# Five expert-sorted batches instead of six, idle TensorE products at both ends, orders placed anew

### What is the reference?

```python
x = _layernorm(x + _L0_attn_ref(x, L0_attn_Wq, L0_attn_Wkv, L0_attn_Wo, L0_attn_bo), axis=-1)
x = _layernorm(x + _L0_xattn_ref(ctx_768, x, mask_BxS2_bk0, ...), axis=-1)
x = _layernorm(x + _L0_ffn_ref(x, L0_ffn_gate_w, L0_ffn_expert_w), axis=-1)

def _L0_ffn_ref(x, gate_w, expert_w):
    logits = xf @ gate_w.T
    w, sel = jax.lax.top_k(logits, TOP_K)          # TOP_K = 2 of 8
    w = jax.nn.softmax(w, axis=1)
    w_full = w_full.at[jnp.arange(n)[:, None], sel].add(w)
    expert_out = jnp.einsum('nc,edc->ned', xf, expert_w)
    return jnp.einsum('ne,ned->nd', w_full, expert_out).reshape(Bb, Tt, C)
```

### What does the change do?

NS becomes 5. Batch 5 is not sorted any more but goes through its eight dense experts, as 6 and 7 do; there are 28 tiles in 14 pairs instead of 32 in 16, and sums for five batches. A new TensorE step, `idle`, multiplies a constant tile of ones, 128x128 by 128x512 in bf16, into bank Y, and nobody reads the result; 14 of them stand around the first projection and 30 behind the last cross-attention of batch 7. The order lists of all engines are written anew. The first and last lines of the lists and all of the rest:

```diff
@@ -31,7 +31,7 @@
-NS = 6
+NS = 5
 REGION = NS * N + P
 TILES = NS * NT * 2 + E
 PAIRS = TILES // 2
@@ -70,248 +70,253 @@
 ORDER = {
     "PE": """
-        0.a_proj:K/A 0.b_ct/B 0.a_proj:V/C 0.a_proj:0/D 0.a_turn:K/E 0.a_proj:1/F 0.a_proj:2/G 0.a_turn:0/A
...
-        7.b_scores:0:0/E 7.b_scores:0:1/A 7.b_scores:0:2/B 6.c_expert:3/G 7.b_pv:0/D 6.c_expert:4/C 7.b_scores:1:0/F
-        7.b_scores:1:1/E 7.b_scores:1:2/A 6.c_expert:5/B 7.b_pv:1/G 6.c_expert:6/D 7.b_ot/F 6.c_expert:7/E 7.b_wo/C
-        7.c_x2t/A 7.c_gate/B 7.c_expert:0/G 7.c_expert:1/D 7.c_expert:2/F 7.c_expert:3/E 7.c_expert:4/C 7.c_expert:5/A
-        7.c_expert:6/B 7.c_expert:7/G
+        0.idle:0 0.idle:1 0.idle:2 0.idle:3 0.a_proj:K/A 0.idle:4 0.idle:5 0.idle:6 0.idle:7 0.idle:8 0.idle:9
+        0.idle:10 0.idle:11 0.idle:12 0.idle:13 0.a_proj:V/B 0.b_ct/C 0.a_proj:0/D 0.a_turn:K/E 0.a_proj:1/F
...
+        6.b_scores:1:2/C 0.s_turn:12/F 7.a_wo:3 6.b_pv:1/D 7.b_ct/E 0.s_mm:11/G 6.b_ot/A 0.s_turn:13/B 7.b_cproj/C
+        6.b_wo/F 0.s_mm:12/D 7.b_zt/E 5.c_expert:7/G 7.b_cturn/A 0.s_mm:13/B 6.c_x2t/F 7.b_proj:q/D 7.b_proj:k/C
+        6.c_gate/E 7.b_proj:v/G 6.c_expert:0/B 7.b_turn:q/A 6.c_expert:1/F 7.b_turn:k/E 6.c_expert:2/G 6.c_expert:3/D
+        7.b_maxc:0/C 7.b_maxc:1/B 6.c_expert:4/A 6.c_expert:5/F 7.b_max:0/G 7.b_max:1/E 7.b_max:2/C 7.b_max:3/B
+        6.c_expert:6/G 7.b_mrow/E 6.c_expert:7/C 7.b_scores:0:0/B 7.b_scores:0:1/D 7.b_scores:0:2/E 7.b_pv:0/A
+        7.b_scores:1:0/B 7.b_scores:1:1/D 7.b_scores:1:2/F 7.b_pv:1/E 7.b_ot/G 7.b_wo/C 7.idle:0 7.idle:1 7.idle:2
+        7.idle:3 7.idle:4 7.idle:5 7.idle:6 7.idle:7 7.idle:8 7.idle:9 7.idle:10 7.c_x2t/A 7.idle:11 7.idle:12
+        7.idle:13 7.idle:14 7.idle:15 7.idle:16 7.idle:17 7.idle:18 7.c_gate/B 7.idle:19 7.c_expert:0/D 7.c_expert:1/F
+        7.idle:20 7.idle:21 7.idle:22 7.idle:23 7.idle:24 7.idle:25 7.idle:26 7.c_expert:2/E 7.c_expert:3/G
+        7.c_expert:4/C 7.c_expert:5/A 7.c_expert:6/B 7.c_expert:7/D 7.idle:27 7.idle:28 7.idle:29
...
     "DVE": """
...
-        6.c_top 6.c_route 6.c_w 6.c_acc:0 6.c_acc:1 6.c_acc:2 6.c_acc:3 0.s_sum 7.b_div:0 0.s_st 6.c_acc:4 1.s_sum
-        6.c_acc:5 0.s_y 7.b_div:1 1.s_st 6.c_acc:6 7.b_otlo 6.c_acc:7 6.c_st 7.b_res 1.s_y 7.b_st 2.s_sum 7.b_x2
-        2.s_st 6.c_y 7.c_lo 3.s_sum 7.c_top 2.s_y 7.c_route 3.s_st 7.c_w 7.c_acc:0 3.s_y 7.c_acc:1 4.s_sum 7.c_acc:2
-        4.s_st 7.c_acc:3 7.c_acc:4 4.s_y 7.c_acc:5 5.s_sum 7.c_acc:6 5.s_st 7.c_acc:7 7.c_st 5.s_y 7.c_y
...
+        6.b_x2 5.c_acc:7 5.c_st 7.b_clo2 6.c_lo 5.c_y 7.b_ss:q 7.b_ss:k 6.c_top 7.b_xn:q 6.c_route 7.b_xn:k 6.c_w
+        6.c_acc:0 7.b_lo:q 6.c_acc:1 6.c_acc:2 7.b_lo:k 0.s_sum 7.b_mxc:0 0.s_st 7.b_mxc:1 7.b_mx:0 7.b_mx:1 7.b_mx:2
+        7.b_mx:3 6.c_acc:3 7.b_mb 0.s_y 1.s_sum 6.c_acc:4 1.s_st 6.c_acc:5 6.c_acc:6 6.c_acc:7 2.s_sum 7.b_div:0 1.s_y
+        6.c_st 2.s_st 7.b_div:1 6.c_y 2.s_y 7.b_otlo 3.s_sum 3.s_st 7.b_res 7.b_st 3.s_y 7.b_x2 4.s_sum 7.c_lo 4.s_st
+        7.c_top 4.s_y 7.c_route 7.c_w 7.c_acc:0 7.c_acc:1 7.c_acc:2 7.c_acc:3 7.c_acc:4 7.c_acc:5 7.c_acc:6 7.c_acc:7
+        7.c_st 7.c_y
...
@@ -372,7 +377,7 @@
         done = {name: sem(f"{name}_done") for name in sorted({step[0] for step in steps.count})
-                if name not in ("w_load", "a_row", *PAIRED)}
+                if name not in ("w_load", "a_row", "idle", *PAIRED)}
         landed = {name: [sem(f"{name}_landed{n}") for n in range(2)] for name in PAIRED}
         w_in = [sem(f"w_in{n}") for n in range(SLOTS)]
@@ -549,7 +554,7 @@
             return [t[:, it, :] for it in range(NT)]
-        fixed = [(half_neg[:], -0.5), (ones[:], 1.0), (val[:, :, :, DH:VW], 1.0)]
+        fixed = [(ones[:], 1.0), (half_neg[:], -0.5), (val[:, :, :, DH:VW], 1.0)]
         fixed += [(t[DH:DH + 1].bitcast(F32), 1.0) for t in (*k2, k2x)]
         fixed += [(k1x[:, :, N + NC_:N + NCP].bitcast(F32), 0.0)]
         fixed += [(t[DC2:P, 1, :].bitcast(F32), 0.0) for t in (c_hi, c_lo)]
@@ -690,6 +695,14 @@
                 if b == 0:
                     s = w_split(name, chunk, c0)
                     pe.wait_ge(done[s[0]], nth(*s))
+
+            def idle(b, n):
+
+                if b == 0:
+                    pe.wait_ge(fill_done, 1)
+                else:
+                    pe.wait_ge(done["a_res"], nth("a_res", b))
+                mm(bank["Y"][:, :], ones[:], ones[:].unsqueeze(1).to_broadcast([P, 4, P]), start=True, stop=True)
             def a_proj(b, u):
                 name, c0 = ("kv", {"K": 0, "V": HKV * DH}[u]) if u in ("K", "V") else ("q", u * G * DH)
@@ -960,7 +973,7 @@
                         ins_ = split_product(o[:, j * D:(j + 1) * D], l_hi, l_lo, r_hi, r_lo, k == 0, k == KC - 1)
                 ins_.then_inc(done["s_mm"], 1)
-            own = dict(c_count=c_count, s_turn=s_turn, s_mm=s_mm, a_proj=a_proj, a_turn=a_turn, a_max=a_max, a_mrow=a_mrow, a_scores=a_scores, a_pv=a_pv, a_ot=a_ot,
+            own = dict(idle=idle, c_count=c_count, s_turn=s_turn, s_mm=s_mm, a_proj=a_proj, a_turn=a_turn, a_max=a_max, a_mrow=a_mrow, a_scores=a_scores, a_pv=a_pv, a_ot=a_ot,
                        a_wo=a_wo, b_zt=b_zt, b_ct=b_ct, b_proj=b_proj, b_cproj=b_cproj, b_turn=b_turn, b_cturn=b_cturn,
                        b_max=b_max, b_maxc=b_maxc, b_mrow=b_mrow, b_scores=b_scores, b_pv=b_pv, b_ot=b_ot, b_wo=b_wo,
                        c_x2t=c_x2t, c_gate=c_gate, c_expert=c_expert)

```

More of the change, by code:

```diff
@@ new lines @@
+        0.a_scores:1:1:1/A 0.a_max:2:2/D 0.a_turn:3/E 0.a_max:2:3/G 0.b_cproj/F 0.a_ot:0/B 0.a_mrow:2/D 1.a_turn:K/C
+        0.a_pv:1:0/G 0.a_pv:1:1/A 0.a_max:3:0/E 0.a_max:3:1/D 0.a_wo:0 0.a_max:3:2/B 0.a_max:3:3/G 0.a_ot:1/A
+        0.a_scores:2:0:0/E 0.a_scores:2:0:1/D 0.a_scores:2:1:0/B 0.a_mrow:3/G 0.a_scores:2:1:1/E 0.a_pv:2:0/D
+        0.a_pv:2:1/C 0.b_cturn/B 0.a_wo:1 0.a_scores:3:0:0/E 0.a_scores:3:0:1/G 0.a_ot:2/D 0.a_scores:3:1:0/F
+        0.a_scores:3:1:1/A 0.a_pv:3:0/C 0.a_pv:3:1/E 0.a_wo:2 1.a_proj:V/B 0.a_ot:3/G 1.a_proj:0/F 1.a_proj:1/D
@@ new lines @@
+        0.a_wo:3 1.a_proj:2/A 1.a_turn:0/C 1.a_turn:1/E 1.a_proj:3/B 0.b_zt/G 1.a_max:0:0/F 1.a_max:0:1/D
+        1.a_max:0:2/A 1.a_max:0:3/B 2.a_proj:K/F 1.a_mrow:0/G 0.b_proj:q/D 1.a_max:1:0/A 0.b_proj:k/B 1.a_max:1:1/G
+        1.a_scores:0:0:0/C 1.a_scores:0:0:1/E 1.a_scores:0:1:0/A 1.a_scores:0:1:1/G 1.a_max:1:2/C 1.a_turn:2/E
+        1.a_max:1:3/A 0.b_turn:q/D 1.a_pv:0:0/G 1.a_pv:0:1/C 0.b_proj:v/F 1.a_mrow:1/A 0.b_maxc:0/B 0.b_turn:k/G
+        1.a_ot:0/E 1.a_max:2:0/C 1.a_max:2:1/F 1.a_max:2:2/A 1.a_max:2:3/D 0.b_maxc:1/B 1.a_scores:1:0:0/C
@@ new lines @@
+        1.b_cproj/B 2.a_max:2:2/C 2.a_scores:1:0:0/G 2.a_scores:1:0:1/E 2.a_scores:1:1:0/D 2.a_scores:1:1:1/F 1.b_zt/G
+        2.a_turn:3/A 2.a_pv:1:0/E 2.a_pv:1:1/C 1.b_cturn/D 1.b_proj:q/F 1.b_proj:k/B 0.c_x2t/G 2.a_max:2:3/E
+        2.a_max:3:0/C 2.a_max:3:1/A 1.b_proj:v/D 2.a_mrow:2/E 2.a_wo:0 2.a_max:3:2/G 2.a_ot:1/C 0.c_gate/D
+        1.b_turn:q/E 3.a_turn:K/A 2.a_max:3:3/F 2.a_wo:1 2.a_scores:2:0:0/G 2.a_scores:2:0:1/C 2.a_scores:2:1:0/D
+        1.b_maxc:0/B 2.a_mrow:3/G 2.a_scores:2:1:1/F 2.a_pv:2:0/C 2.a_pv:2:1/D 1.b_maxc:1/G 2.a_scores:3:0:0/E
@@ new lines @@
+        2.a_scores:3:0:1/F 2.a_ot:2/B 2.a_scores:3:1:0/C 1.b_turn:k/D 2.a_pv:3:0/E 2.a_scores:3:1:1/G 0.c_count/F
+        2.a_wo:2 2.a_pv:3:1/C 1.b_max:0/A 3.a_proj:V/B 2.a_ot:3/E 1.b_max:1/F 1.b_max:2/G 1.b_max:3/D 3.a_proj:0/C
+        3.a_proj:1/A 3.a_proj:2/B 2.a_wo:3 1.b_mrow/F 3.a_proj:3/E 3.a_turn:0/G 3.a_turn:1/D 1.b_scores:0:0/C
+        1.b_scores:0:1/A 1.b_scores:0:2/F 4.a_proj:K/B 3.a_max:0:0/E 3.a_max:0:1/C 3.a_max:0:2/A 1.b_pv:0/F
+        3.a_max:0:3/G 1.b_scores:1:0/E 1.b_scores:1:1/C 1.b_scores:1:2/A 3.a_max:1:0/D 3.a_max:1:1/E 3.a_max:1:2/G
@@ new lines @@
+        3.a_max:1:3/C 3.a_mrow:0/F 1.b_pv:1/A 3.a_scores:0:0:0/D 3.a_scores:0:0:1/F 3.a_scores:0:1:0/E
+        3.a_scores:0:1:1/G 1.b_ot/C 2.b_ct/A 3.a_turn:2/D 3.a_pv:0:0/F 3.a_pv:0:1/E 2.b_cproj/G 3.a_mrow:1/A
+        3.a_max:2:0/B 3.a_max:2:1/C 1.b_wo/F 3.a_ot:0/E 2.b_zt/D 3.a_max:2:2/A 3.a_max:2:3/B 3.a_scores:1:0:0/C
+        3.a_scores:1:0:1/F 3.a_scores:1:1:0/G 3.a_scores:1:1:1/A 2.b_cturn/D 3.a_turn:3/C 3.a_pv:1:0/F 2.b_proj:q/E
+        2.b_proj:k/B 3.a_max:3:0/D 2.b_proj:v/F 3.a_mrow:2/G 3.a_pv:1:1/C 3.a_max:3:1/A 3.a_wo:0 1.c_x2t/D 3.a_ot:1/F
@@ new lines @@
+        2.b_turn:q/G 3.a_max:3:2/C 3.a_scores:2:0:0/E 3.a_max:3:3/A 1.c_gate/D 3.a_scores:2:0:1/F 3.a_wo:1
+        2.b_maxc:0/B 3.a_mrow:3/C 3.a_scores:2:1:0/A 3.a_scores:2:1:1/E 3.a_pv:2:0/D 2.b_turn:k/F 3.a_pv:2:1/C
+        4.a_turn:K/G 3.a_scores:3:0:0/A 3.a_scores:3:0:1/E 3.a_ot:2/B 1.c_count/D 3.a_scores:3:1:0/C
+        3.a_scores:3:1:1/A 3.a_pv:3:0/E 3.a_wo:2 2.b_maxc:1/F 2.b_max:0/C 3.a_pv:3:1/B 2.b_max:1/D 2.b_max:2/E
+        2.b_max:3/A 4.a_proj:V/G 3.a_ot:3/F 4.a_proj:0/C 4.a_proj:1/B 3.a_wo:3 2.b_mrow/D 4.a_proj:2/E 4.a_turn:0/A
@@ new lines @@
+        4.a_turn:1/G 4.a_proj:3/F 2.b_scores:0:0/C 2.b_scores:0:1/B 2.b_scores:0:2/D 4.a_max:0:0/E 4.a_max:0:1/C
```

(62 more changed lines are left out.)

345 lines of the change are left out of this document (124 added, 221 removed).

### What does the profiler show before the change?

How to read it: one execution, slowest core, us unless ns; L and a number is a source line. 1 busy time by engine, 2 the same in 40 slices (tenths; PEclk the granted TensorE clock), 3 DMA queues, 4 the chain that set the end, 5 groups by cost and what they waited for, 6 DMA issues and landing times.

```text
span 640.8 us, 13294 instructions
## 1 busy us (share of the span) xinstructions
PE 595.0 (93%) x4688; PEld 564.5 (88%) x4688; DVE 506.9 (79%) x1234; ACT 360.3 (56%) x694; POOL 231.7 (36%) x225
## 2 busy tenths in 40 slices
PE   2799989999999999999999999999999999999672
...
DVE  3966599598879798889887888888888883676887
...
PEclk9979999999999999999999999999998999999967
...
GB/s 227 133 140 2 1 35 2 2 18 22 19 26 26 22 18 2 18 53 21 18 35 2 38 2 43 9 22 18 36 22 19 74 107 111 159 146 99 130 151 66
DMA packets 30592, 33.54 MB, mean 52 GB/s; under 512 B 5208, under 2 KB 26880, under 8 KB 30528
## 3 DMA queue, kind: packets, MB, share of 16 engines
...
## 4 chain that ended last, share of the span: by engine, by line
PE 81%; DVE 8%; POOL 4%; issue 4%; DMA 1%; ACT 0%; POOLq 0%; SPq 0%; DVEq 0%; ACTq 0%
PE bank_C L749 3%; PE bank_E L749 3%; POOL prob L1293 3%; PE bank_B L749 3%; PE bank_Y L772 3%; PE bank_Y L773 2%; PE bank_Y L774 2%; PE bank_F L749 2%; PE bank_D L749 2%; PE bank_G L749 2%; PE bank_A L749 2%; PE bank_D L880 2%; PE bank_A L880 2%; DVE mx L1396 2%; PE bank_A L686 2%
## 5 line engine op out<-in xcount | busy, mean ns | idle before, releaser
L1227 POOL TENSOR_TENSOR rot_c<-rot_c,rot_s 128x512 f32<-128x512 f32 x40 | 51.5, 1290 | 110.3 <-DVE rot_s L1379 109.7
L772 PE MATMUL bank_Y<-w_hi,att_hi 128*128 128x256 f32 x128 | 37.8, 295 | 0.0
L1273 POOL TENSOR_TENSOR ri<-ss,half_neg 128x8 f32<-128x8 f32 x16 | 26.3, 1649 | 31.2 <-DVE ss L1460 31.2
L773 PE MATMUL bank_Y<-w_lo,att_hi 128*128 128x256 f32 x128 | 36.3, 283 | 0.0
L774 PE MATMUL bank_Y<-w_hi,att_lo 128*128 128x256 f32 x128 | 36.1, 282 | 0.0
L1293 POOL DMA_INDIRECT prob<-ys,row_at x24 | 23.3, 969 | 25.9 <-DMA ys<-rot_s 17.9
L1290 POOL DMA_INDIRECT xs<-arena,row_at x12 | 11.9, 993 | 38.8 <-DVE row_at L1615 36.0
L1037 ACT ACTIVATE t<-bank_A 64x512 fp32r<-64x512 f32 x36 | 21.3, 591 | 8.2 <-PE bank_A L686 7.5
L772 PEld LDWEIGHTS bank_Y<-w_hi,att_hi 128*128 128x128 f32 x128 | 24.2, 189 | 0.4
L773 PEld LDWEIGHTS bank_Y<-w_lo,att_hi 128*128 128x128 f32 x128 | 24.2, 189 | 0.1
L774 PEld LDWEIGHTS bank_Y<-w_hi,att_lo 128*128 128x128 f32 x128 | 24.1, 189 | 0.0
...
...
## 6 DMA issues: line engine op xcount, KB each, us to landing
...
```

The lines of the kernel that those rows point to most:

```text
L772: mm(o, l_hi, r_hi, start=(g == 0 and it == 0 and p == 0), stop=False, skip_group_check=True)
L773: mm(o, l_hi, r_lo, start=False, stop=False, skip_group_check=True)
L1227: tt(rot[n % 2], rot[n % 2], rot_s[n % 2][:].rearrange("p t h d -> p (t h) d"), ALU.add).then_inc(done["a_rot"], 1)
L1273: tt(ri[n][:], ss[n][:], half_neg[:], ALU.pow).then_inc(done["b_ri"], 1)
```

### How fast was the old version?

| what | before |
|---|---|
| time, median of 3 | 640.58 us |
| profiled execution: its own time, its span | 642.69 us, 640.8 us |
| TensorE (PE) busy, share of the span | 595.0 us, 93%, x4688 |
| VectorE (DVE) busy | 506.9 us, 79% |
| ScalarE (ACT) busy | 360.3 us, 56% |
| GpSimd (POOL) busy | 231.7 us, 36% |
| chain that ended last, by engine | PE 81%; DVE 8%; POOL 4%; issue 4%; DMA 1% |
| PE busy in the 100 us from 500 to 600 us | 95.4 us |
| granted clock 36 to 40, 40 to 44, 44 to 48 us | 0.80, 0.50, 0.84 |
| granted clock 492 to 496, 496 to 500 us | 0.55, 0.60 |
| VectorE starts the last batch's second attention division, ends its last norm | 600.5 us, 638.2 us |

### What was expected?

TensorE was taken to bound the kernel from 48 to 600 us, VectorE behind. 640.6 + 6.5 (second division later) - 10 (tail) - 0.5 (idle products) - 1.5 (start) = 635.1, said as 635 us, range 629 to 641 us.

### What happened to the run time?

New time over old: 1.0152, so slower.

Against runs of the kernel before, taken in turns with it, the changed kernel takes 650.98 us (median of four, 650.80 to 651.67), the kernel before 641.12 us; the ratio is 1.0152, with a 95% interval from 1.0111 to 1.0192. It is slower by about 10 us, outside the predicted range of 629 to 641 us and on the other side of the kernel before. The profiled executions took 642.69 us before and 651.67 us after (9.0 us more), their spans are 640.8 and 649.5 us. The kernel before was run again beside each experiment, with medians of 641.1 to 643.4 us, so kernels are best compared by their ratios to it. One run of experiment 4 took 661.97 us, where the others of its kernel took 650.7 to 652.3, and is left out of its ratio as a slow one.

What follows compares the result with a forecast made beforehand.

Steps and rivals of the forecast that it cites:

- The bound: Whole kernel: TensorE bounds it from 48 to 600 us, VectorE behind 600 us, with 35 of 41 us busy.
- The added products: TensorE part: batch 5's 96 dense products add 11.3 us, net 7.1 us; gaps of 500 to 600 us absorb about half.
- The last batch's second division: Last batch's attention: its second division, begun at 600.5 us before, would come near 607 us.
- The tail behind the division: VectorE behind the last batch's second division: 37 us of work and waits shrink by about 10 us to 27 us.
- The start: First twelve products at half speed and the lower clock of 36 to 48 us: 1.5 us back.
- The way to the other side: Dense products find no gap, clock falls in more stretches, last batch's chain holds the tail: 643 us; slower by over 0.2%: 0.10.

Runs made afterwards that it cites:

- experiment 4: The 14 idle products around the first projection left out, against the changed kernel; measured 652.15 us, ratio 1.0134 to the kernel before.

### Why was the prediction wrong?

The main cause of the loss is at the end of the kernel and not in the added products. At 590 us TensorE had 26.3 us of useful work left both before and after the change; that rest took 50.8 us before and 59.5 us after. In the new order the last batch's chain comes later in it: VectorE adds batch 0 ahead of the last batch's maxima, which end at 597.3 us instead of 581.4, and two of batch 6's experts are left on TensorE to stand behind these maxima, where there were eight. TensorE then runs from one short wait to the next, its granted clock is 0.50 for 27 us (593.7 to 600.5 and 603.9 to 624.4 us), and that is where the last batch's chain runs. With idle products in these waits, and nothing else changed, the kernel took 646.4 us instead of 651.0, and its ratio to the kernel before fell from 1.0152 to 1.0078. The half clock is therefore about half of the loss, and the rest, with the gain that was forecast and did not come, was not isolated in a run of its own: the traces show the last batch's later maxima, but neither five sorted batches in the old order nor the batch sums placed behind the maxima with the clock held were tried.

**The bound.** Said: TensorE bounds the kernel up to 600 us, VectorE behind. It was busy 159.4 of 160 us from 240 to 400, and its first wait of over 1 us for VectorE behind 96 us began at 589.9 us. From 580 to 600 us VectorE was busy 18.8 us of 20 after the change, 14.05 before, and TensorE waited 3.9 us for it. The change moved the border between the two forward by 10 us; the prediction kept it where it had been.

**The added products.** Said: 11.3 us more, 4.2 less, 7.1 net, half of the 4.6 us of gaps absorbed. The useful work of TensorE grew by 5.6 us. The gaps of 500 to 600 us took in none of it, they were 4.6 us before and 4.9 after; what paid for it were the two half-clock stretches that went, which had lost 6.8 us up to 590 us. When 80 of the 96 dense products were taken out of the kernel with the clock held (9.4 us at 0.118 us each, 7.9 us by the busy time), the time did not change, 647.6 against 646.4 us, with ratios of 1.0075 and 1.0078. That run kept batch 5's additions in VectorE, so it clears the products and not the whole of the dense batch. A busy engine whose order is fixed is not by that the limit: by the traces batch 7's self-attention behind 500 us, which waits for VectorE and ScalarE step by step, set the pace, and the products lay in between.

**The last batch's second division, said for 607 us.** This is the step that failed most: it came at 616.6 us. With the clock held by idle products it came at 610.35 us, so 6.3 of the 9.6 us are the clock. From the end of the maxima to this division the chain took 19.1 us before, 19.4 after and 14.0 with the clock held: the new order had shortened it by 5 us, and the half clock took that back. Batch 0's sum in front of the maxima is a delay of about 3.5 us: with it moved behind them the maxima ended 3.8 us earlier and the division came at 613.1 us, again with half clock in between (19.6 us from one to the other). The prediction priced the clock only where it had fallen before, and took for granted that idle products would hold it. They were placed behind the last output projection, from 622.6 us on, too late for the fall at 593.7 us. Leaving these out changed nothing (652.1 us, ratio 1.0132), as the half clock then cost the last batch's first expert what seven of the products had cost in TensorE's path; nor did leaving out those at the start (652.2 us, 1.0134).

**The tail behind the division, said to shrink from 37 to 27 us.** It shrank from 37.7 to 30.3 us. The direction was right, and 7.4 of 10 us came. The prediction took what was left for the last batch's chain at 27 us; it measured 30.3, and 30.5 with the clock held. VectorE's sums did not hold its last part: there VectorE waited 0.54 us for TensorE ahead of each of the last additions, as the last batch's experts follow each other every 1.41 us. Nor is a sum that leaves the tail all gain. With, among other steps, batch 2's sum put back behind the division and batch 0's moved from in front of the maxima to behind them, the division came 3.5 us earlier, the tail was 4.5 us longer (34.8 us), and the kernel took 652.3 us.

**The start, said to give 1.5 us.** About 2 us came: at 240 us TensorE had done 219.1 us of useful work instead of 217.1. It was the new order's and not the idle products', as without these it was 219.1 us too. By 480 us the lead was gone (454.8 against 455.9 us). The half-clock losses over the span did not shrink, though the stretches at 38 and 492 us went: 10.1 us before, 11.9 after. A stretch at half clock costs according to what runs in it: before, 8.5 us of it lay at the very end with no product in it and 10.2 us in a stretch where VectorE was the limit, with 8.8 us busy.

**The way to the other side, said for 643 us.** Its parts came: the gaps took in none of the dense products (though leaving most of these out gave no time back), there was more half-clock time, and the tail was held by the last batch's chain. The size was 8 us short, as it counted one extra fall where it was cheap, and none in the last batch's attention.
